# Product keys: exponentials kept in PSUM, heads joined by accumulating transposes, softmax weights folded into the exponential's bias

### Which function is being tuned?

```python
sim = jnp.einsum('pbnhd,hkpd->pbnhk', q, keys)          # 2 x 32 per head
sx, ix = jax.lax.top_k(sim[0], TOPK)                    # TOPK = 8
sy, iy = jax.lax.top_k(sim[1], TOPK)
all_scores = (sx[..., :, None] + sy[..., None, :]).reshape(b, n, H, TOPK * TOPK)
scores, pk = jax.lax.top_k(all_scores, TOPK)
...
h = gelu_new(h)                                         # act_t holds it for all 1024 experts
h = jax.nn.softmax(scores, axis=-1) * h
out = jnp.einsum('bnhk,bnhkd->bnd', h, wu)
```

### What does the change do?

The exponentials go to two PSUM areas of two banks each, in place of four SBUF buffers. Their bias holds the maximum and the logarithm of the softmax sum (`shift`), so `soft` comes out as finished weights. This takes an Ln on ScalarE for each tile; the reciprocal, the negated maxima and the diagonal matrices go. The blocks of `selected` are transposed against the identity and accumulated in PSUM over the heads. There is one accumulator of two banks where there were two. VectorE forms the sum of the eighth head, GpSimd the other seven. The next tile's similarities and first maxima move from head 4 to head 1, its second maxima from head 5 to head 4, and the small operations follow in heads 4 to 6. The diff, cut to its core:

```diff
-        diag = [mm.sb(f"diag_recip_z{u}", [P, PH, P]) for u in range(2)]
+        lz = mm.sb("log_z", [P, PH])
         sums = [mm.sb(f"sums{r}", [P, NK, NK]) for r in range(RING)]
-        soft = [mm.sb(f"soft{r}", [P, NE]) for r in range(RING)]
         sel = [mm.sb(f"selected{r}", [P, NE]) for r in range(RING)]
         wgt = mm.sb("weighted", [P, EB, P])
         pk = mm.sb("pk_out", [P, NT, D])
         idle = mm.sb("idle", [P, 1])
+        soft = s.pair[2:4]
+        ct = s.bank[2:4]
...
+        def outer_sum(eng, u, h):
+            return eng.tensor_tensor(sums[h % RING][:], bc(sim[u][:, h, :], 2, NK), bc(sim[u][:, PH + h, :], 1, NK), ALU.add)
...
+                    for h in range(PH):
+                        if n is not None and h < GH:
+                            if h == 0:
+                                g.wait_ge(sim_done, n + 1)
+                            ring_free(g, sel_done, n, h, RING)
+                            outer_sum(g, u, h).then_inc(sums_done, 1)
+                        if h == 4 and nxt is not None:
+
+                            g.wait_ge(top_done, nxt + 1)
+                            row, col = top[:, 0:PH, :], top[:, PH:Q, :]
+                            g.tensor_tensor(comb[:].rearrange("p h (a b) -> p h a b", a=PK), bc(row, 3, PK), bc(col, 2, PK), ALU.add).then_inc(comb_done, 1)
...
-                    ct = s.bank[2 + 2 * u:4 + 2 * u]
                     for h in range(PH):
                         if h == 0 and nxt is not None:
                             pe.wait_ge(xt_done, nxt + 1)
                             pe.matmul(s.bank[0][:], xt[:], s.keymat[:], start=True, stop=True).then_inc(sim_ready, 1)
                         if n is not None:
-                            if h == 0:
-                                pe.wait_ge(diag_done, n + 1)
                             pe.wait_ge(sel_done, n * PH + (h + 1))
+                            if h == 0 and prev is not None:
+
+                                pe.wait_ge(wgt_done, prev * 2 + 2)
                             for j in range(EB):
-                                last = pe.matmul(ct[j // 4][:, P * (j % 4):P * (j % 4 + 1)], sel[h % RING][:, P * j:P * (j + 1)], diag[u][:, h, :],
-                                                 start=h == 0 and j % 4 == 0, stop=h == PH - 1, skip_group_check=True)
+                                last = pe.matmul(ct[j // 4][:, P * (j % 4):P * (j % 4 + 1)], sel[h % RING][:, P * j:P * (j + 1)], s.ident[:],
+                                                 start=h == 0 and j % 4 == 0, stop=h == PH - 1, is_transpose=True, skip_group_check=True)
                             last.then_inc(head_in, 1)
...
-                            a.wait_ge(sums_done, n * PH + (h + 1))
-
-                            ring_free(a, sel_done, n, h)
-                            a.activation(soft[r][:], sums[r][:].rearrange("p i j -> p (i j)"), ACT.Exp, bias=neg_max[u][:, h:h + 1]).then_inc(soft_done, 1)
+                            if h == 0:
+                                a.wait_ge(shift_done, n + 1)
+                            if h < GH:
+                                a.wait_ge(sums_done, n * GH + (h + 1))
+                            else:
+                                a.wait_ge(last_sums_done, n + 1)
+
+                            ring_free(a, sel_done, n, h, SOFT)
+                            a.activation(soft[h % SOFT], sums[h % RING][:].rearrange("p i j -> p (i j)"), ACT.Exp,
+                                         bias=shift[u][:, h:h + 1]).then_inc(soft_done, 1)
                         if nxt is not None:
                             if h == 0:
                                 if not (isinstance(nxt, int) and nxt == 0):
 
                                     a.wait_ge(sim_ready, nxt)
                                 a.activation(xt[:], s.xnT[:, at(nxt, P)], ACT.Copy).then_inc(xt_done, 1)
-                            if h == 7:
+                            if h == 5:
                                 a.wait_ge(rel_done, nxt + 1)
                                 a.activation(rel[:], rel[:], ACT.Exp).then_inc(rexp_done, 1)
-                        if h == 1 and n is not None:
-
-                            a.wait_ge(rz_done, n + 1)
-                            for k in range(PH):
-                                last = a.activation(diag[u][:, k, :], s.ident[:], ACT.Copy, scale=rz[:, k:k + 1])
-                            last.then_inc(diag_done, 1)
-                        if h == 6 and prev is not None:
+                            if h == 6:
+                                a.wait_ge(z_done, nxt + 1)
+                                a.activation(lz[:], lz[:], ACT.Ln).then_inc(lz_done, 1)
+                        if h == 4 and prev is not None:
                             a.wait_ge(out_ready, prev + 1)
-                            a.activation(pk[:, at(prev, 1), :].rearrange("p a d -> p (a d)"), s.bank[6][:, 0:D], ACT.Copy).then_inc(out_kept, 1)
+                            a.activation(pk[:, at(prev, 1), :].rearrange("p a d -> p (a d)"), s.bank[1][:, 0:D], ACT.Copy).then_inc(out_kept, 1)
...
-                            ring_free(v, head_in, n, h)
-                            v.scalar_tensor_tensor(sel[r][:], sums[r][:].rearrange("p i j -> p (i j)"), best[u][:, h, PK - 1:PK], soft[r][:],
+                            ring_free(v, head_in, n, h, RING)
+                            v.scalar_tensor_tensor(sel[r][:], sums[r][:].rearrange("p i j -> p (i j)"), best[u][:, h, PK - 1:PK], soft[h % SOFT],
                                                    ALU.is_ge, ALU.mult).then_inc(sel_done, 1)
-                        if h == 1 and prev is not None:
+                        if h == 0 and prev is not None:
 
                             v.wait_ge(head_in, prev * PH + PH)
                             if not (isinstance(prev, int) and prev == 0):
                                 v.wait_ge(out_ready, prev)
                             for k in range(2):
-                                v.tensor_tensor(wgt[:, 4 * k:4 * k + 4, :], s.bank[2 + 2 * w + k][:].rearrange("p (j t) -> p j t", t=P),
+                                v.tensor_tensor(wgt[:, 4 * k:4 * k + 4, :], ct[k][:].rearrange("p (j t) -> p j t", t=P),
                                                 s.act[:, 4 * k:4 * k + 4, at(prev, P)], ALU.mult).then_inc(wgt_done, 1)
+                        if h == 4 and n is not None:
+
+                            v.wait_ge(sel_done, n * PH + 4)
+                            outer_sum(v, u, GH).then_inc(last_sums_done, 1)
                         if nxt is not None:
-                            if h == 4:
+                            if h == 1:
 
                                 v.wait_ge(sim_ready, nxt + 1)
                                 v.tensor_tensor(sim[w][:].rearrange("p q k -> p (q k)"), s.bank[0][:], s.keyrow[:], ALU.add).then_inc(sim_done, 1)
@@ -1836,21 +1843,21 @@
                                 for q in range(Q):
                                     ins = v.max(top[:, q, :], sim[w][:, q, :])
                                 ins.then_inc(top_done, 1)
-                            if h == 5:
+                            if h == 4:
                                 v.wait_ge(comb_done, nxt + 1)
                                 v.memset(idle[:], 0.0)
                                 for k in range(PH):
                                     ins = v.max(best[w][:, k, :], comb[:, k, :])
                                 ins.then_inc(best_done, 1)
+
+                                v.wait_ge(best_done, nxt + 1)
+                                v.tensor_tensor(rel[:], best[w][:], bc(best[w][:, :, 0], 2, PK), ALU.subtract).then_inc(rel_done, 1)
+                            if h == 5:
+                                v.wait_ge(rexp_done, nxt + 1)
+                                v.tensor_reduce(lz[:], rel[:], AX_X, ALU.add).then_inc(z_done, 1)
                             if h == 6:
-                                v.wait_ge(best_done, nxt + 1)
-                                v.tensor_scalar(neg_max[w][:], best[w][:, :, 0], -1.0, None, ALU.mult)
-                                v.tensor_tensor(rel[:], best[w][:], bc(best[w][:, :, 0], 2, PK), ALU.subtract).then_inc(rel_done, 1)
-                            if h == 7:
-                                v.wait_ge(rexp_done, nxt + 1)
-                                v.tensor_reduce(rz[:], rel[:], AX_X, ALU.add).then_inc(z_done, 1)
-                                v.wait_ge(z_done, nxt + 1)
-                                v.reciprocal(rz[:], rz[:]).then_inc(rz_done, 1)
+                                v.wait_ge(lz_done, nxt + 1)
+                                v.scalar_tensor_tensor(shift[w][:], lz[:], -1.0, best[w][:, :, 0], ALU.mult, ALU.subtract).then_inc(shift_done, 1)
...
-        s.bank = [m.ps(f"bank{i}", [P, W]) for i in range(8)]
+        psum = m.ps("bank", [P, 8, W])
+        s.bank = [psum[:, i, :] for i in range(8)]
```

(30 more changed lines are left out.)

### What did one profiled run look like?

One profiled execution on the slowest core, in us unless ns is written; L12 is line 12 of the kernel. 1 busy time (PEld: TensorE's weight loads), 2 busy tenths in 40 slices (PEclk: granted clock), 3 DMA queues, 4 the chain that ended last, 5 costly groups with the idle time before them and its releaser, 6 DMA issues. The chain is left out here.

```text
span 1589.4 us, 22678 instructions
## 1 busy us (share of the span) xinstructions
PE 1264.8 (80%) x7986; PEld 987.6 (62%) x7986; DVE 1087.2 (68%) x1896; ACT 688.3 (43%) x1437; POOL 608.9 (38%) x347
## 2 busy tenths in 40 slices
PE   2569999999984769367769999999976878878785
PEld 1247787778773537332227777777546867777675
DVE  6855666655656422534687888887249999999996
ACT  5553333333332234438863333332344453544533
POOL 0033554333532000024301111110048989888895
PEclk9769999999996669769989999999889899889999
DMA  1000000000000020010000000001100000000000
GB/s 42 15 1 1 0 0 0 0 0 0 0 1 10 1 57 1 1 45 1 0 27 1 0 0 0 0 0 37 50 1 0 1 0 0 0 0 0 0 0 27
DMA packets 16873, 12.75 MB, mean 8 GB/s; under 512 B 3895, under 2 KB 14652, under 8 KB 16700
## 3 DMA queue, kind: packets, MB, share of 16 engines
q1 hardware_dynamic: 16828, 12.18, 2.7%
HBM read 11.12 MB, written 1.05 MB: 8 GB/s over the span
## 5 line engine op out<-in xcount | busy, mean ns | idle before, releaser
L1759 PE MATMUL bank<-diag_recip_z,selected 128*128 128x128 f32 x2048 | 272.5, 293 | 82.4 <-DVE selected L1818 80.2
L1733 POOL TENSOR_TENSOR sums<-sim 128x1024 f32<-128x1024 f32 x128 | 320.3, 2527 | 34.8 <-DVE selected L1818 34.8
L1759 PEld LDWEIGHTS bank<-diag_recip_z,selected 128*128 128x128 f32 x2048 | 256.9, 205 | 108.0 <-DVE selected L1818 98.3
L1818 DVE SCALAR_TENSOR_TENSOR selected<-sums,best,soft 128x1024 f32<-128x1024 f32 x128 | 276.8, 2191 | 4.3 <-issue 2.5
L477 POOL TENSOR_TENSOR off<-at,levels 128x512 f32<-128x512 f32 x80 | 117.4, 1485 | 201.7 <-DVE at L511 163.9
L1782 ACT ACTIVATE soft<-sums,neg_max 128x1024 f32<-128x1024 f32 x128 | 144.9, 1144 | 81.4 <-POOL sums L1733 80.5
L1392 POOL TENSOR_TENSOR vb<-v_tern,beta_k 128x512 f32 (+1 forms) x32 | 33.3, 1042 | 273.3 <-PE bank L1517 233.7
L1166 POOL TENSOR_TENSOR raw<-rope_part 128x512 f32<-128x512 f32 x32 | 42.5, 1329 | 235.5 <-DVE rope_part L1062 235.5
L642 PE MATMUL bank<-tt,off 128*128 128x128 f32 x640 | 93.7, 297 | 5.4 <-DVE tt L533 4.8
L642 PEld LDWEIGHTS bank<-tt,off 128*128 128x128 f32 x640 | 85.6, 210 | 6.9 <-issue 6.9
L579 ACT ACTIVATE rr<-bank 128x512 f32<-128x512 f32 x80 | 47.8, 597 | 95.4 <-PE bank L642 95.4
(11 more groups left out here) (364 smaller groups left out, 2659.0 us busy)
## 6 DMA issues: line engine op xcount, KB each, us to landing
w<-L_ffn_W SPq DMA_DIRECT2D x8, 256.0 KB
x<-L_attn_x SPq DMA_DIRECT2D x2, 512.0 KB, 4.6
wq_bn<-L_ffn_w_q SPq DMA_DIRECT2D x1, 1024.0 KB, 5.0
out<-pk_out SPq DMA_DIRECT2D x4, 256.0 KB, 2.3
wk<-L_attn_WkT SPq DMA_DIRECT2D x1, 512.0 KB, 3.9
wv<-L_attn_WvT SPq DMA_DIRECT2D x1, 512.0 KB, 4.9
wq<-L_attn_WqT SPq DMA_DIRECT2D x1, 512.0 KB, 3.4
wo<-L_attn_WoT SPq DMA_DIRECT2D x1, 512.0 KB, 4.8
```

What stands on the lines that cost most here:

```text
L1733: g.tensor_tensor(sums[h % RING][:], bc(sim[u][:, h, :], 2, NK), bc(sim[u][:, PH + h, :], 1, NK), ALU.add).then_inc(sums_done, 1)
L1759: last = pe.matmul(ct[j // 4][:, P * (j % 4):P * (j % 4 + 1)], sel[h % RING][:, P * j:P * (j + 1)], diag[u][:, h, :], start=h == 0 and j % ...
L1818: v.scalar_tensor_tensor(sel[r][:], sums[r][:].rearrange("p i j -> p (i j)"), best[u][:, h, PK - 1:PK], soft[r][:], ALU.is_ge, ALU.mult).t ...
```

### How long did it take before?

| What | us |
|---|---|
| time of the kernel, median of 3 (1591.26 to 1593.97) | 1592.92 |
| span of the profiled execution | 1589.4 |
| one tile in the middle of the stage, 1348.77 to 1373.65 | 24.88 |
| of it VectorE busy | 23.43 |
| of it GpSimd busy | 22.02 |
| of it TensorE busy, at a granted clock of 0.79 | 21.57 |
| of it ScalarE busy | 11.94 |
| one selection (`selected`), least / median / most of 128 | 1.26 / 2.27 / 2.93 |

### What was predicted before the run?

VectorE was taken to bound a tile: about 17.9 us of work, plus about 2.5 of table-load wait and 0.6 for accumulator and weight-sum chain, making 21.0. Saving 3.9 times 16, 62 us, gave 1531 us, range 1500 to 1560.

### What happened to the run time?

The edit saved 4.2% of the run time.

The kernel after takes 1525.67 us (median of 4 runs, 1525.27 to 1526.09) beside 1592.79 us before. The ratio is 0.958 with a 95% interval of 0.9566 to 0.9593, so the change makes the kernel 67.1 us or 4.2% faster. The profiled execution spans 1523.5 us, and a tile in the middle of the stage takes 20.67 us, from 1344.90 to 1365.57.

What follows compares the result with a forecast made beforehand.

Steps and rivals of the forecast that it cites:

- The selection and GpSimd's sums hold each other through SBUF reads; with one operand in PSUM a selection takes 1.27 us: VectorE's eight selections a tile: contention for SBUF reads; with the exponentials in PSUM they take 10.2 us instead of 17.5.
- A table load at each switch between Exp and Ln, 2.5 us of wait a tile: ScalarE: two loads of 1.28 us a tile, between seventh and eighth exponential, leave VectorE waiting about 2.5 us.
- One sum on VectorE at about 2.0 us: VectorE takes over one of the eight sums a tile from GpSimd, adding about 2.0 us to VectorE's work.
- The negated maximum's 1.80 us for one of 0.2: On VectorE, the negated maximum of 1.80 us for eight elements goes; a small operation of 0.2 takes its place.
- What stays on VectorE, 5.5 us: VectorE's remaining work a tile (similarity, weighting, the maxima, small operations) is 5.5 us, within a total of about 17.9.
- The single accumulator and the chain of the weight sum, 0.6 us: The single accumulator and the short chain of the weight sum cost 0.6 us more a tile.
- TensorE isn't the limit: Transposed blocks at about 156 ns against 266 for a matmul's two passes take TensorE from 21.6 us to about 14.5.
- GpSimd at 15.7 us a tile: GpSimd falls to seven sums of some 1.95 us and a combination of 2.0, 15.7 us, and leads no longer.

### Why was the prediction right in its time, and where its steps were off?

Forecast were 1531 us with a range of 1500 to 1560; measured were 1525.67. A tile was put at 21.0 us and takes 20.67. The main cause of the outcome is the exponentials' move to PSUM. With both its large operands in SBUF a selection takes turns with GpSimd's sums; with one in PSUM the two run side by side, and a selection takes 1.275 us instead of 2.19. The move is shown by itself: with only that move, and the single accumulator and the earlier weighting that it needs, the kernel took 1483.6 us instead of 1592.4; with only that move undone, the changed kernel took 1610.9 instead of 1525.7. The rest of the change costs 42 us on top of it.

- **The selection and GpSimd's sums hold each other through SBUF reads; with one operand in PSUM a selection takes 1.27 us.** Right. All 128 take 1.26 to 1.28 us, 26 of them wholly inside one GpSimd instruction, which rules out that GpSimd slows them even so. With the operand back in SBUF they take 2.01 on average, up to 2.93, and none lies inside a GpSimd instruction. The Trainium skill (SBUF — State Buffer, "Who interferes with whom") says that a VectorE instruction with two SBUF inputs contends with a GpSimd instruction that reads SBUF, and one with at most one SBUF input, outside VectorE's two-port modes, doesn't. The trace agrees: 2.01 us against 1.275 by the place of one input alone. It calls the contention an exclusive lock, and the trace agrees here too: each of the 78 selections that began beside a GpSimd instruction ended 1.08 us after it.
- **A table load at each switch between Exp and Ln, 2.5 us of wait a tile.** Right in mechanism, a little too dear. Each tile has two loads of 1.283 us; the waits at the selections and at `shift` are 41.8 us or 2.6 a tile, of which removing the logarithm takes 32.6. The time falls by 31.0 us, 1.9 a tile. The Trainium skill (ScalarE: Activation LUTs, "Table sets: the hidden batching unit") names one set that holds both exp and ln. Here the loads alternate all the same, 16 ahead of Ln and 16 ahead of Exp; what one set would give wasn't tried, and the kernel with a copy in the logarithm's place is the nearest to it.
- **One sum on VectorE at about 2.0 us.** The term was under-sized: it took 2.32 us. The sum reads two operands in SBUF, so it takes turns with GpSimd as the selections did before: each of the 16 ended 1.08 us after a GpSimd instruction, and with the exponentials back in SBUF the one that found GpSimd idle took 1.21 us. It was also added in full, and that is wrong: taking it away brought 7.9 us and not 16 x 2.32 = 37.1. VectorE, freed of it, waited 27.3 us more at its selections. By the trace the wait is for ScalarE's copy of the output, moved ahead of the sixth exponential, and for the matmuls that feed it.
- **The negated maximum's 1.80 us for one of 0.2.** Half right. `shift` takes 0.51 us and waits 0.27, and the differences `rel`, counted as unchanged, went from 0.21 to 0.78. That is 1.56 us a tile for these two, where 0.4 was counted.
- **What stays on VectorE, 5.5 us.** Over-sized. In the tile before, VectorE's 23.43 us less 17.0 for its eight selections and 1.87 for the negated maximum leave 4.6; in the tile after, its 18.12 less 10.0 for the selections, 2.4 for the sum and 0.6 for `shift` leave 5.1, with `rel`'s growth in it. This surplus hid the shortfall of the sum and of `shift`, so that VectorE's total (17.9 forecast, 18.12 measured) is as close as it is by luck in part.
- **The single accumulator and the chain of the weight sum, 0.6 us.** Somewhat over-sized: VectorE's weighting waits 4.5 us in all for TensorE, 0.3 a tile.
- **TensorE isn't the limit.** Right: 12.72 us of 20.67, where 14.5 was forecast. A transposed block took 165 ns on average (168.9 us over 1024), where 156 was forecast. With plain matmuls in their place the kernel took 18.4 us more, of which 14.5 us is a longer wait for the last head; so beside the rest of the change the transposes are worth about a fourth of the net gain, at the change of tile and not by room on TensorE.
- **GpSimd at 15.7 us a tile.** Right: 15.2, with sums of 2.04 that are longer than the 1.95 counted, since VectorE's own sum slows some of them (1.91 with all eight sums on GpSimd), and a `comb` of 1.07 in place of 2.0.
- **What the prediction lacked** is that the parts compete. It summed VectorE's work and let the parts add up, so it could not see that the PSUM move alone would be worth 109 us. It took TensorE's 21.6 us for work. At a granted clock of 1.00 it is 17 us (21.57 x 0.79), and the low clock went with TensorE's waits for selections. With the selections at 1.27 us and plain f32 matmuls the tile took 17.84 us, TensorE being busy for 17.21 of them at a granted clock of 1.00. So the diagonal matmuls had room down to that tile. Of the 42 us that the rest of the change cost, 31 were the logarithm and 8 the moved sum. With the logarithm left out and all eight sums on GpSimd the changed kernel took 1486.97 us, and 3 us are left to the 1483.64 of the move alone, for the transposes, the new order and the copy's place together. The logarithm lay on the chain between VectorE and ScalarE.

### What carries over to other kernels?

Where VectorE and GpSimd are both nearly full and their instructions vary in length, look for the VectorE instructions with two large SBUF operands, and put one operand in PSUM before any work is moved: here that was worth 109 us by itself. An operation that is moved to VectorE with two SBUF operands brings the waiting back, as the moved sum did. Price each further piece alone, since a change that is faster as a whole may carry parts that cost (here 42 us), and a piece taken off the fullest engine gives back only what no other wait takes. The busy time of TensorE is to be read with the granted clock beside it.

### What did the hardware show?

- TensorE's granted clock was 0.86 with transposes and 1.00 with plain f32 matmuls against the same identity, in the same 245 us of the stage. The transposes finish sooner and leave TensorE idle longer (85.2 us of the stretch against 41.1), so kind and idle time aren't told apart by this pair. The kernel before, without transposes in this stage, was granted 0.92 with 48.3 us idle; with transposes and the logarithm replaced by a copy it was 0.91 with 81.8 idle. So transposes aren't needed for a lower clock. The Trainium skill (TensorE: Matmul & The Clock Gate, "Part 4: PE-mode transpose") says that the full clock doesn't engage for transposes. The trace differs, and it decides: from 1357.75 to 1367.99 us of the kernel after, the granted clock was 1.00 (2.4 GHz), 32 of TensorE's 44 recorded matmuls were transposes, and eight of them took 1.09 us. The lower clock shows in the similarity matmuls, 848 ns each beside the transposes and 630 beside the plain matmuls.
- An 8-element VectorE operation can take 1.80 us while GpSimd runs: it lasts until GpSimd's instruction is over. In the kernel before, each of the 16 `neg_max` (8 elements, 1.80 us on average) ended 0.03 us after a GpSimd instruction. In the kernel after, each of the 16 `shift` (8 elements, 0.51 us) ended 0.03 us after one and each of the 16 `rel` (64 elements, 0.78 us) 0.08 us after one. With the exponentials back in SBUF, 15 of 16 `shift` found GpSimd idle and took 0.16 us. `shift` and `rel` read two operands in SBUF. `neg_max` reads one, and why it waits too wasn't isolated. The top-eight searches of `best`, which also read one, didn't wait: in the kernel after all 128 lay inside a GpSimd instruction and took 0.20 to 0.22 us.
